# Mamba's scan loop with eight turned inputs and 15 pooled C products, and the experts' gate ahead of the shared expert's products

### What is the reference?

```python
# Mamba: 384 channels, 16 states, 36 positions an image; once forward, once on the flipped sequence
delta = softplus(dt @ dt_w.T + dt_b)
def step(hst, ins):
    dA = exp(d_t[..., None] * A)                      # the decays
    hst = dA * hst + (d_t * u_t)[..., None] * B_t[:, None, :]
    y = einsum('bds,bs->bd', hst, C_t)
# experts: 8 in 4 groups; a token keeps its 2 best groups and in them its 2 best experts
scores = softmax(x @ gate_w)
s = scores + gate_b                                   # ranks the groups, then the experts
out = routed(top-2 weights, swiglu(h1 * h3) @ W2) + shared_ffn(x)
```

### Which lines change?

Eight of the 32 units are turned: du is transposed once for each direction (tokens on the partitions, with the B rows beside it), ScalarE multiplies it by the unit's column of B as the scale of a copy, and TensorE transposes the result back into the unit's PSUM slot, where the scan reads it and writes over it. The decays of these units go to SBUF. GpSimd's B products, and the loads of B rows, are left for the other 24 units. 15 units instead of 10 are pooled, with rings of three. ScalarE copies all rows of the projection, with a bias that makes the row of ones, in place of VectorE's copy of the dt rows, and copies the backward delta to SBUF. In the experts the gate's products go ahead of the shared expert's, and the softmax and the ranking of groups stand ahead of VectorE's first tile; the rest of the ranking is spread behind tiles 1, 2 and 3.

```diff
+POOLED_UNITS = (1, 4, 7, 10, 11, 12, 14, 16, 18, 20, 22, 23, 25, 26, 27)
+TURNED_UNITS = (11, 13, 19, 21, 23, 25, 26, 29)
+DECAYS_AT = {11: 6, 13: 11, 19: 16, 21: 19, 23: 20, 25: 23, 26: 26, 29: 28}
+TIMES_B_AT = {11: 9, 13: 11, 19: 18, 21: 18, 23: 20, 25: 22, 26: 25, 29: 26}
+TURN_AT = ((2, 4, 5), (12, 13, 14))
+KEEP_AT = ((5, 6, 7), (13, 15, 17))
+KEPT_RING = 3
...
+        turned = list(TURNED_UNITS)
+        plain = [n for n in range(UNITS) if n not in turned]
+        pooled = list(POOLED_UNITS)
         own = [n for n in range(UNITS) if n not in pooled]
...
+        def slot(n):
+
+            at = BANK % TP if n in turned else 0
+            return hs[n % HS_RING][:, at:at + YCOLS]
...
-                pe.wait_ge(dt_copied, d + 1)
+                pe.wait_ge(x_copied, d + 1)
                 if d == 1:
 
-                    pe.wait_ge(x_copied, 2)
+                    pe.wait_ge(duT_done, TILES)
...
+            def turn_du(d, t):
+
+                if t == 0:
+                    pe.wait_ge(du_done, DT if d == 0 else DIR1)
+                    if d == 0:
+                        pe.wait_ge(item_copied, 1 + DT)
+                    else:
+                        pe.wait_ge(delta_copied, 1)
+                    pe.wait_ge(x_copied, d + 1)
+                else:
+                    pe.wait_ge(duT_done, TILES * d + t)
+                bank, at = free_banks[0], slice(t * TP, (t + 1) * TP)
+                for k in range(DT):
+                    pe.transpose(bank[0:TP, k * P:(k + 1) * P], du[d][:, k, at], ident[:])
+                rows = slice(B_ROW, B_ROW + N_STATE)
+                pe.transpose(bank[0:TP, D_INNER:D_INNER + N_STATE], dbl[d][rows, at], ident[rows, rows]).then_inc(du_turned, 1)
+
+            def turn_back(n):
+
+                j = turned.index(n)
+                pe.wait_ge(scaled, j + 1)
+                if n - HS_RING in pooled:
+                    pe.wait_ge(scan_done, n - HS_RING + 1)
+                else:
+                    pe.wait_ge(c_done, own.index(n - HS_RING) + 1)
+                for k in range(DT):
+                    for t in range(TILES):
+                        a = k * TOK + t * TP
+                        last = pe.transpose(slot(n)[:, a:a + TP], buT[j % 2][:, t, k * P:(k + 1) * P], ident[0:TP, 0:TP])
+                last.then_inc(bu_back, 1)
...
             for n in range(UNITS):
-                if n - POOL_LAG in pooled:
-                    total_pooled(n - POOL_LAG)
-                if n in own:
-                    total(n)
-                if n == 0:
-                    skips(0)
+                for d in range(2):
+                    for t in range(TILES):
+                        if n == TURN_AT[d][t]:
+                            turn_du(d, t)
                 if n == 3:
                     xproj(1)
                 if n == 6:
                     dt_(1)
                 if n == 8:
                     skips(1)
+                if n - POOL_LAG in pooled:
+                    total_pooled(n - POOL_LAG)
+                if n + HS_RING in turned:
+                    turn_back(n + HS_RING)
+                if n == UNITS - 1:
+                    for late in range(UNITS - POOL_LAG, UNITS - 1):
+                        if late in pooled:
+                            total_pooled(late)
+                if n in own:
+                    total(n)
+                if n == 0:
+                    skips(0)
...
-                act.activation(dbl[d][B_ROW:XP, :], x_banks[d][B_ROW:XP, 0:TOK], ACT.Copy).then_inc(x_copied, 1)
+                act.activation(dbl[d][:], x_banks[d][0:XP, 0:TOK], ACT.Identity, bias=cols[0:XP, 2, 0:1]).then_inc(x_copied, 1)
...
+            def keep_delta():
+                act.wait_ge(delta_done, DIR1)
+                act.activation(flat(delta1), free[:, 0:YCOLS], ACT.Copy).then_inc(delta_copied, 1)
...
+                if n in turned:
+                    if turned.index(n) >= 2:
+                        act.wait_ge(scan_done, turned[turned.index(n) - 2] + 1)
...
+                    if n in turned:
+                        out = decay[turned.index(n) % 2][:, k, :]
+                    else:
+                        out = kept[1][:, k, :] if n == 0 else slot(n)[:, k * TOK:(k + 1) * TOK]
                     last = act.activation(out, (delta, delta1)[d][:, k, :], ACT.Exp, scale=a_neg[:, k, s:s + 1])
...
+            def keep_duT(d, t):
+                act.wait_ge(du_turned, TILES * d + t + 1)
+                act.activation(duT[d][:, t, :], free_banks[0][0:TP, 0:D_INNER + N_STATE], ACT.Copy).then_inc(duT_done, 1)
+
+            def times_b(n):
+                (d, s), j = divmod(n, S), turned.index(n)
+                act.wait_ge(duT_done, TILES * (d + 1))
+                if j >= 2:
+                    act.wait_ge(bu_back, j - 1)
+                for t in range(TILES):
+                    last = act.activation(buT[j % 2][:, t, :], duT[d][:, t, 0:D_INNER], ACT.Copy,
+                                          scale=duT[d][:, t, D_INNER + s:D_INNER + s + 1])
+                last.then_inc(scaled, 1)
...
             for n in range(UNITS):
-                decays(n)
+                if n not in turned:
+                    decays(n)
...
-                if n == 9:
+                for d in range(2):
+                    for t in range(TILES):
+                        if n == KEEP_AT[d][t]:
+                            keep_duT(d, t)
+                if n == 10:
                     other_parts()
-                if n == 10:
+                if n == 11:
                     other_softplus()
+                if n == 12:
+                    keep_delta()
+                for later in turned:
+                    if n == DECAYS_AT[later]:
+                        decays(later)
+                    if n == TIMES_B_AT[later]:
+                        times_b(later)
...
-            for n in range(1, UNITS):
+            for n in range(1, UNITS + POOL_LAG):
                 d, s = divmod(n, S)
-                pool.wait_ge(du_done, DT if d == 0 else DIR1)
-                pool.wait_ge(b_in[n % ROW_RING], 16 * (n // ROW_RING + 1))
-                if n >= RING:
-                    pool.wait_ge(scan_done, n - RING + 1)
-                pool.tensor_tensor(bu[n % RING][:], du[d][:], b_row[n % ROW_RING][:].unsqueeze(1).to_broadcast([P, DT, TOK]),
-                                   ALU.mult).then_inc(bu_done, 1)
+                if n in plain:
+                    i = plain.index(n)
+                    pool.wait_ge(du_done, DT if d == 0 else DIR1)
+                    pool.wait_ge(b_in[i % ROW_RING], 16 * (i // ROW_RING + 1))
+                    if i >= RING:
+                        pool.wait_ge(scan_done, plain[i - RING] + 1)
+                    pool.tensor_tensor(bu[i % RING][:], du[d][:], b_row[i % ROW_RING][:].unsqueeze(1).to_broadcast([P, DT, TOK]),
+                                       ALU.mult).then_inc(bu_done, 1)
                 if n - POOL_LAG in pooled:
                     times_c(n - POOL_LAG)
...
-            def dt_rows(d):
-                dve.wait_ge(x_mm, d + 1)
-                dve.wait_ge(ones_set, d + 1)
-                dve.tensor_copy(dbl[d][0:DT_RANK, :], x_banks[d][0:DT_RANK, 0:TOK]).then_inc(dt_copied, 1)
...
             def scan(n):
-                dve.wait_ge(decay_done, n + 1)
-                dve.wait_ge(bu_done, n + 1)
-                x, a = flat(bu[n % RING]), hs[n % HS_RING][:, 0:YCOLS]
-                o = a
+                dve.wait_ge(decay_done, decay_order.index(n) + 1)
+                o = slot(n)
+                if n in turned:
+                    j = turned.index(n)
+                    dve.wait_ge(bu_back, j + 1)
+                    x, a = o, flat(decay[j % 2])
+                else:
+                    i = plain.index(n)
+                    dve.wait_ge(bu_done, i + 1)
+                    x, a = flat(bu[i % RING]), o
                 if n in pooled:
                     i = pooled.index(n)
-                    o = flat(kept[i % 2])
-                    if i >= 2:
-                        dve.wait_ge(cp_done, i - 1)
+                    o = flat(kept[i % KEPT_RING])
+                    if i >= KEPT_RING:
+                        dve.wait_ge(cp_done, i - KEPT_RING + 1)
                 if n >= S:
                     x, a, o = x[:, ::-1], a[:, ::-1], o[:, ::-1]
                 dve.tensor_tensor_scan(o, a, x, 0.0, ALU.mult, ALU.add).then_inc(scan_done, 1)
...
-                if n == 5:
-                    dt_rows(1)
-                if n == 11:
+                if n == 10:
                     other_steps()
...
                 for c in range(THIRDS):
-                    if i == 0:
-                        pe.wait_ge(*feat_done[c])
...
             def gate():
 
                 pe.wait_ge(*W_g.ready)
+                for c in range(THIRDS):
+                    pe.wait_ge(*feat_done[c])
...
+            gate()
...
                 hidden(i, 0, ps1, mm1, h1_done)
-                if i == 0:
```

(123 more changed lines are left out.)

### What did one profiled run look like?

The page is one execution under the profiler, slowest core; times in us unless marked ns, Lnnn a source line. Parts: engine busy times, 40 slices in busy tenths (PEclk is TensorE's granted clock), DMA queues, the critical chain, the costliest instruction groups (busy, mean ns, idle before and its releaser), DMA issues. The chain is left out here.

```text
span 327.1 us, 4436 instructions; the slowest of 8 cores (323.2 to 327.1 us)
## 1 busy us (share of the span) xinstructions
PE 276.9 (85%) x1545; PEld 194.7 (60%) x1545; DVE 238.4 (73%) x378; ACT 168.0 (51%) x349; POOL 138.3 (42%) x95
## 2 busy tenths in 40 slices
PE   8997899999799868793866666799989899997797
PEld 7454568686666634351322223667878767885566
DVE  0778899991223699999999999478850468638873
ACT  1868995810034849583445554186434266455230
POOL 0000389540020499998999991151312052001100
PEclk9999999999959989999899999999999999999999
DMA  7925971000000699579499600000000000000000
GB/s 150 198 85 129 226 190 36 28 24 12 0 0 6 117 231 303 157 153 203 79 205 225 153 0 0 2 0 2 2 2 0 0 2 2 0 2 1 0 2 27
DMA packets 19151, 24.16 MB, mean 74 GB/s; under 512 B 4580, under 2 KB 17105, under 8 KB 19034
## 3 DMA queue, kind: packets, MB, share of 16 engines
q1 hardware_dynamic: 19130, 23.89, 31.6%
HBM read 23.55 MB, written 0.33 MB: 73 GB/s over the span
## 5 line engine op out<-in xcount | busy, mean ns | idle before, releaser
L1205 POOL TENSOR_TENSOR mb_bu<-mb_du,mb_b_row 128x864 f32<-128x864 f32 x31 | 62.8, 2058 | 1.1 <-DVE mb_hs L1254 1.0
L1022 PE MATMUL mb_ps_y<-mb_prod,ident 128*128 128x512 f32 (+1 forms) x88 | 40.4, 584 | 26.7 <-DVE mb_prod L1262 26.7
L1022 PEld LDWEIGHTS mb_ps_y<-mb_prod,ident 128*128 128x128 f32 x88 | 15.8, 198 | 49.3 <-DVE mb_prod L1262 37.5
L431 PE MATMUL tok_ring<-tok_wts,tok_stem_pt 120*96 120x288 f32 (+1 forms) x160 | 41.3, 409 | 4.1 <-DVE tok_wts L695 2.5
L1254 DVE TENSOR_TENSOR_SCAN mb_hs<-mb_hs,mb_bu 128x864 f32<-128x864 f32 x21 | 40.9, 1947 | 0.0
L611 POOL TENSOR_TENSOR tok_wts<-tok_wts,tok_coords_b 96x576 f32<-96x576 f32 x7 | 20.9, 2994 | 42.4 <-DVE tok_wts L689 42.4
L431 PEld LDWEIGHTS tok_ring<-tok_wts,tok_stem_pt 120*96 120x96 f32 (+1 forms) x160 | 25.3, 163 | 17.7 <-issue 2.7
L1135 ACT ACTIVATE mb_hs<-mb_free,mb_a_neg 128x288 f32<-128x288 f32 x48 | 20.2, 474 | 21.6 <-DVE mb_prod L1262 18.6
L1135 ACT ACTIVATE mb_hs<-mb_delta,mb_a_neg 128x288 f32<-128x288 f32 x45 | 20.2, 492 | 15.4 <-DVE mb_prod L1262 13.1
L548 ACT ACTIVATE tok_wts<-tok_coords_b,tok_pix_xy 120x576 f32<-120x576 f32 x35 | 24.9, 778 | 0.0
L1262 DVE TENSOR_TENSOR mb_prod<-mb_hs,mb_c_row 128x864 f32<-128x864 f32 x22 | 23.3, 1057 | 0.8
(11 more groups left out here) (354 smaller groups left out, 556.7 us busy)
## 6 DMA issues: line engine op xcount, KB each, us to landing
mb_b_row<-bc_scratch SPq DMA_DIRECT2D x32, 144.0 KB, 5.9
mb_c_row<-bc_scratch SPq DMA_DIRECT2D x32, 144.0 KB, 5.7
tok_coords_b<-offset_scratch SPq DMA_DIRECT2D x7, 540.0 KB, 9.9
w_exp_w<-in_e_w SPq DMA_DIRECT2D x6, 384.0 KB
tok_w_dcn<-in_dcn_w SPq DMA_DIRECT2D x1, 1152.0 KB, 9.6
w_mlp_w<-in_ffn_w SPq DMA_DIRECT2D x2, 576.0 KB
tok_patches<-in_patches SPq DMA_DIRECT2D x6, 168.0 KB, 4.3
w_inp_w<-in_in_w SPq DMA_DIRECT2D x1, 576.0 KB
```

The costliest lines, as they stand in the source:

```text
L431: return pe.matmul(ps_smp[n % 2][h][:, 0:HALF_SMP], stem_pt[0:rows, n, k, :], wts[n % HAT_RING][0:rows, k, h * HALF_SMP:(h + 1) * HALF_SMP ...
L1022: last = pe.matmul(ps_y[:, at_cols], ident[:], flat(x)[:, at_cols], start=n == 0, stop=n == UNITS - 1)
L1205: pool.tensor_tensor(bu[n % RING][:], du[d][:], b_row[n % ROW_RING][:].unsqueeze(1).to_broadcast([P, DT, TOK]), ALU.mult).then_inc(bu_done, 1)
```

### How long did it take before?

| what | time |
| --- | --- |
| three runs | 327.04, 327.22 and 327.81 us |
| the profiled execution | 328.43 us; its span on the slowest core, core 7, is 327.1 us |
| Mamba's loop on VectorE, first scan to last C product | 112.64 to 203.81 us |
| ScalarE, one decay of 128 x 288 | 0.47 to 0.49 us |
| layer norm of the experts ends, first product of TensorE | 288.66 us |
| VectorE idle before the gate's logits, which it takes at 291.81 us | 3.17 us |
| VectorE idle before its first tile, at 293.46 us | 1.25 us |
| TensorE's first product behind VectorE's fourth tile | 307.52 us |

### Faster or slower?

Faster: a run takes 2.4% less time than it did.

The changed kernel takes 319.21 us (median of 4 runs, 318.57 to 319.85); the kernel before, timed beside it, takes 327.22 us (327.04 to 327.81). The ratio is 0.9755, with a 95% interval of 0.9729 to 0.9782: about 8.0 us faster. Its profiled execution took 318.57 us, and the slowest core's span is 317.2 us. Medians, ratios and means over executions leave disturbed executions out (here one of 355.41 us of the kernel before).

A forecast was written before the change was run, and what follows sets the result against it. The prediction took VectorE to bound Mamba's loop and TensorE to wait for VectorE until the experts' fourth tile. Its sum was 327.2 - 4.7 (Mamba) - 2.8 (experts) = 319.7 us, given as 320.0 us, range 317.6 to 323.2.

The forecast's parts named there:

- The direction and the bound: Whole kernel: faster by over 0.3%, chance 0.94; Mamba's loop bound by VectorE, busy 9.90 of 10 us.
- two terms of its sum: The savings added up: 4.7 us in Mamba's loop and 2.8 us in the experts.
- Mamba, forecast as 4.7 us: Mamba's loop: five C products (5.3 us) and a dt row copy leave VectorE, less 1.0 us for waits.
- a copy of 0.4 us: Mamba's loop: a dt row copy leaves VectorE, saving some 0.4 us.
- The allowance: Mamba's loop: 1.0 us taken off the saving for waits from added work that doesn't fit into idle time.
- ScalarE and TensorE had room: Mamba's loop: both have idle time, and the eight units' scalings and transposes seem to fit before each unit's scan.
- three scalings of a unit: Mamba's loop, ScalarE: the B product of a turned unit as three scalings, about 1.5 us a unit.
- nine transposes: Mamba's loop, TensorE: nine transposes for the B product of a turned unit, about 1 us by estimate.
- The feared delay of 1.2 us per turned unit: Mamba's loop: over 1.2 us VectorE delay per turned unit, 9.6 us for eight, gives 329 us; slower had chance 0.03.
- The experts, forecast as 2.8 us: Experts: with the gate first, softmax (1.25 us) and group ranking (1.55 us) leave the path, saving 2.8 us.
- softmax and group ranking fit ahead of the first tile: Experts: gate logits come about 1.5 us earlier, so both fit into VectorE's idle time before its first tile.
- the stretch behind the fourth tile: Experts: TensorE's work behind the fourth tile stays as long as it was.

The follow-up runs named there:

- Mamba's part alone: The changed kernel with the experts' function of the kernel before; 321.63 us, ratio 0.9833 to the kernel before.
- the experts' part alone: The kernel before with only the changed experts' part (gate first, softmax and group ranking ahead of the first tile); 327.2 us, ratio 0.998.

### Why the prediction came out near, and which of its steps missed

The forecast was 320.0 us with a range of 317.6 to 323.2, and the kernel took 319.2 us. The direction and the bound were right. That the total came so near is partly luck: two terms of its sum were off in opposite directions.

**The main cause.** VectorE bounded Mamba's loop, and the loop became shorter because five C products (the multiplication by C behind a scan) left it for GpSimd. With Mamba's part alone the kernel took 321.6 us where the kernel before took 326.9. With the turned inputs kept (the products with B made by ScalarE and TensorE) and the five C products put back on VectorE it took 327.5 us, so the turned inputs by themselves are worth nothing. With the five products on GpSimd and no turned input it took 331.6 us, as GpSimd then held VectorE up. It takes both: the turned inputs clear GpSimd, and only the C products shorten the engine that is the bound.

**Mamba, forecast as 4.7 us, was 5.3 to 5.9 us.** The forecast took five products of 1.057 us and a copy of 0.4 us off VectorE and put 1.0 us back for waits. On VectorE a product costs 1.09 us in the stream (2.95 against 1.86 us from scan to scan) and the copy 0.37 us; 5 x 1.09 + 0.37 = 5.8 us is nearly the whole difference on a core without new waits (84.9 to 79.0 us between first and last C product). The allowance is the term that was mis-sized: four cores had no new wait. The other four, those that came to their first C product earliest, took 1.3 to 1.7 us more: on core 7 one scan waits 1.16 us and one 0.74 us for ScalarE's decays. But the kernel before had such waits too (a loop of 88.0 us on the two cores that began at 112 us, 84.9 on the others). In the two profiles the loop is 5.9 us shorter on the mean of 8 cores (85.7 to 79.8). Over all profiled kernels with the old Mamba part (two) and with the changed one in full (three) waits lengthened it by 0.4 and by 0.8 us on the mean, so new waits took 0.4 us, where 1.0 had been allowed, and left 5.6 (85.3 to 79.7). The timed runs of Mamba's part alone give 5.3 to 5.5 us.

**ScalarE and TensorE had room,** as forecast, if barely: ScalarE was busy for all of the 10 us from 160 us on. The three scalings of a unit took 1.61 us together (forecast as 1.5), nine transposes 0.93 us at full clock and 1.67 us at half (forecast as 1). The feared delay of 1.2 us per turned unit did not occur: VectorE is busy for 9.9 of every 10 us from 140 to 190 us, where all eight turned units lie. How narrow the order is shows when it is kept for other pooled units: with the C products put back, one late transpose cost VectorE 2.56 us at once.

**The experts, forecast as 2.8 us, gave 2.3 us at most.** That softmax and group ranking fit ahead of the first tile was right: at full clock the fourth tile starts 15.24 us behind the first product, before 17.87 us, which is 2.6 us. The forecast left two things out. The gate's products now wait for the last third of the features, which starts the experts 0.3 us later. And on four of eight cores TensorE's clock fell behind the gate, which cost 1.6 us more (37.5 against 35.9 us) and left 0.6 us there. The step that failed is the silent one that the shared expert's products would run as fast as before. As the kernel is timed by its slowest core, the experts' part alone took 327.2 us against 327.3, although its cores were 1.5 us faster on the mean. That the stretch behind the fourth tile stays as long as it was held at full clock: 20.7 us to the end after, 20.6 before.

**The parts and the whole.** By their ratios the parts give 5.5 and 0.7 us, the whole change 8.0 us. The interval of Mamba's part alone (3.2 to 7.8 us) is wide enough to hold the difference. By the mean of all cores the parts give 5.3 and 1.5 us, and the changed kernel has 316.3 us against 323.6 and 323.8 us of the kernel before in the two series of the experiments, 7.3 to 7.5 us, though not timed side by side. Whether anything but scatter is left between 6.9 and this stays open.

**What the order does to the clock.** With the gate's products directly behind the layer norm, the clock fell on 17 of 32 cores in four profiled kernels (4 of 8 in the changed one, 3 with the experts' part alone, 7 with the C products back on VectorE, 3 without turned inputs); with 12 products of 288 columns ahead of them, or the experts as before, on 0 of 24 in three. So the fall comes with this order and is not chance alone; which cores it hits, nothing read here foretells. The fall begins 1.4 to 2.8 us behind the experts' first product (on core 7 after between 282.1 and 282.2 us, 2.4 us behind). Ahead of it TensorE was busy in the trace nearly throughout: transposes with short gaps, then for 1.6 us the gate's products of 8 columns, each with its weight load, then on most of these cores some of the shared expert's products of 288 columns. The Trainium skill, in "TensorE: Matmul & The Clock Gate", section "What's actually happening", says that the clock follows how busy the engine has been of late, and that the point of change varies with when the work begins. The traces fit the second: the same program falls on some cores and not on others. The clock fell behind a stretch that the trace shows busy for 1.59 of 1.60 us, so the busy time of a trace does not foretell it; what does, no run here settles.

### What carries over to other kernels?

When two engines are both full, find the one that the other waits for, and price a move by the time from one start to the next on that engine; freeing the second engine pays only as room for the first one's work. Moving tiny matrix products to the front of a stage can cost the clock of the wide ones behind them; put some wide products first, and compare all cores, since a slowest-core time hides a gain that only some cores get. An order tuned for one assignment of work is not the order for another.

### What did the runs show of the hardware beyond the forecast?

The first three scans of Mamba's loop (128 x 288, both inputs in SBUF) take as long as GpSimd lets them. Their group in the kernel before, on core 0, where GpSimd multiplies without a pause beside them:

```profile
L1303 DVE TENSOR_TENSOR_SCAN mb_hs<-mb_kept,mb_bu 128x288 f32<-128x288 f32 x3 | 6.2, 2131 | 0.0
```

and on core 3, where GpSimd waits for a row of B and has gaps:

```profile
L1303 DVE TENSOR_TENSOR_SCAN mb_hs<-mb_kept,mb_bu 128x288 f32<-128x288 f32 x3 | 2.1, 749 | 2.1 <-ACT mb_kept L1135 2.1
```

It is 0.75 us each there, and a mean of 2.13 us beside GpSimd's products (1.38 us for the first, 2.50 and 2.51 us for the others). GpSimd's own products of 128 x 864 beside these two take 2.46 us instead of 2.01. The loop's other scans, three times as long and with one input in PSUM, take 1.95 us beside the same products. The Trainium skill, in "SBUF — State Buffer", section "Who interferes with whom", says that a VectorE instruction with two SBUF inputs contends with a GpSimd one that reads SBUF, and that one with at most one SBUF input, outside the modes that use two ports, does not; the traces agree. This is part of why the start of the loop scatters over 6 to 7 us between cores, in either kernel: before, cores 2 and 3, whose second and third scan took 0.73 us each, reached the first C product at 112.0 and 111.8 us, the others, whose third took 2.5 us, at 115.3 us or later.

In the experts a VectorE operation with its input in SBUF also took 0.93 us where it started just behind a GpSimd product, and 0.30 us clear of it (128 x 288). Which operations meet there depends on the order of both engines, so a reordering moves such costs as well as work.
